# Two attention layers: 128-row and paired 64-row projections, values and first context earlier, two quads packed for the output projection

### What does this kernel compute?

```python
x = x + scan_block(group_norm(x))              # (4, 16, 16, 192); not touched
t = tokens(x)                                   # 4 images x 256 tokens x 192
t = t + attn(ln(t))                             # causal; 12 heads of 16
# attn: qkv = h @ W_attn + b; s = q @ k.T / 4, masked; softmax(s) @ v; @ W_proj + b
v = ln(t)
h = ln(v) * ln1_g + ln1_b
qkv = h @ in_w.T + in_b                         # 12 heads of 16, no mask
ctx = softmax(q @ k.T / 4) @ v_heads
v = v + ctx @ out_w.T + out_b
v = v + gelu(v @ mlp_w1 + b1) @ mlp_w2 + b2
t = t + v + moe(ln(v) * g + b)                  # 4 experts, top 2; not touched
```

### What does the change do?

In both layers:

- `hT` has its own buffer: 128 channels on 128 partitions, and the other 64 channels twice, on partitions 0 to 63 and 64 to 127. The weights are laid out to match.
- A projection is a matmul of 128 rows and one of 64 rows. The 64-row matmuls come in pairs (queries on rows 0 to 63, keys on rows 64 to 127; likewise the two token tiles of the values), with separate PSUM banks. VectorE copies the first keys, ScalarE the rest.
- The bank plan and TensorE's order are new, and the same for both layers: the values are projected after the first quad's exponential scores, the first quad's context comes before the third quad's maxima are turned. VectorE copies the values before it shifts the second quad's queries.
- Contexts of quads 0 and 1 are divided into the two halves of the slots of one block, and turned back and projected as one; quad 2 goes alone, into a buffer with zeros in the other half. The output projection has 2 parts in place of 3.
- In the second layer a core's own query tokens are picked by VectorE and ScalarE, in two scaled additions, in place of TensorE's matmuls.

The diff, cut to its core (`-` before, `+` after; TensorE's order of before is that of `attention` in the kernel above):

```diff
-        hT = xg
-        hT_own = conv[:, :].rearrange("p (c l) -> p c l", c=2)
-        cT = sp_three[:, 2, :].rearrange("p (q l) -> p q l", q=QUADS)
+
+        hT = sb("hT", [128, 2, TOKENS])
+        hT_own = sb("hT_own", [128, 2, TILE])
+        own_part = sb("own_part", [128, 2, TILE])
+        own_g = sb("own_g", [128, TILES, 2])
+
+        cT = sp_three[:, 2, 0:2 * TOKENS].rearrange("p (q l) -> p q l", q=2)
...
-        MAX_SLOT = ((0, 1), (2, 0), (0, 3))
-        EXP_SLOT = ((1, 2), (2, 0), (2, 3))
+        MAX_SLOT = ((0, 1), (3, 0), (0, 1))
+        EXP_SLOT = ((1, 2), (2, 3), (1, 2))
+        TURN_BANK = (2, 4, 1)
+        CONTEXT_BANK = (0, 1, 6)
+        PROJ_BANK = (7, 0)
...
+        def qk_bank(l, g, part):
+
+            return banks[:, (4, 6, 4)[g] + part, 0:TILE if l == 1 and part == 0 else TOKENS]
+
+        def turned(l, g):
+
+            return banks[:, TURN_BANK[g], 0:queries_of(l)]
+
+        def context_bank(g, tile):
+
+            return banks[:, CONTEXT_BANK[g], TILE * tile:TILE * (tile + 1)]
...
-                        for c in range(2):
-                            mm = nc.tensor.transpose(h_psum(c)[:, TILE * tl:TILE * (tl + 1)],
-                                                     h_tok[:, tl, HALF * c:HALF * (c + 1)], ident)
+                        nc.tensor.transpose(h_psum(0)[:, TILE * tl:TILE * (tl + 1)], h_tok[:, tl, 0:128], ident)
+                        at = slice(TILE * tl, TILE * (tl + 1))
+                        nc.tensor.transpose(h_psum(1)[0:64, at], h_tok[:, tl, 128:WIDTH], ident)
+                        mm = nc.tensor.matmul(h_psum(1)[64:128, at], h_tok[:, tl, 128:WIDTH], ident, start=True,
+                                              stop=True, tile_position=(0, 64), skip_group_check=True)
...
-                    if l == 1:
-
-                        pe.wait_ge(own_done, 1)
-                        for c in range(2):
-                            for tl in range(TILES):
-                                mm = nc.tensor.matmul(banks[0:HALF, 4 + c, 0:TILE], h_tok[:, tl, HALF * c:HALF * (c + 1)],
-                                                      own_ident[:, tl, :], start=(tl == 0), stop=(tl == TILES - 1))
-                        mm.then_inc(own_turned, 1)
...
+                    w_rest = w_qkv[l][:, QK_COLS + WIDTH:]
+
+                    def tokens_of(part):
+                        return hT_own if l == 1 and part == 0 else hT
+
+                    def project_first(g, part):
+
                         at = 128 * (2 * g + part)
-                        if n >= 2:
-                            pe.wait_ge(qk_copied[l], n - 1)
-                        tokens = hT_own if l == 1 and part == 0 else hT
-                        halves(qk_bank(l, n), lambda c: w_qkv[l][:, c, at:at + 128],
-                               lambda c: tokens[:, c, :]).then_inc(qk_done[l], 1)
-
-                    def values(tl):
-
-                        mm = halves(v_psum[:, tl, :], lambda c: hT[:, c, TILE * tl:TILE * (tl + 1)],
-                                    lambda c: w_qkv[l][:, c, 2 * QUADS * 128:])
-                        if tl == TILES - 1:
-                            mm.then_inc(v_done[l], 1)
+                        nc.tensor.matmul(qk_bank(l, g, part), w_qkv[l][:, at:at + 128], tokens_of(part)[:, 0, :],
+                                         start=True, stop=False, skip_group_check=True)
+
+                    def project_rest(g):
+
+                        for part in range(2):
+                            rows = slice(64 * part, 64 * (part + 1))
+                            mm = nc.tensor.matmul(qk_bank(l, g, part), w_rest[rows, 128 * g:128 * (g + 1)],
+                                                  tokens_of(part)[rows, 1, :], start=False, stop=True,
+                                                  tile_position=(64 * part, 0), skip_group_check=True)
+                        mm.then_inc(qk_done[l], 1)
+
+                    def project(g):
+
+                        for part in range(2):
+                            project_first(g, part)
+                        project_rest(g)
+
+                    def values():
+
+                        for tl in range(TILES):
+                            nc.tensor.matmul(v_psum[:, tl, :], hT[:, 0, TILE * tl:TILE * (tl + 1)],
+                                             w_qkv[l][:, QK_COLS:QK_COLS + WIDTH], start=True, stop=False,
+                                             skip_group_check=True)
+                        for tl in range(TILES):
+                            rows = slice(64 * tl, 64 * (tl + 1))
+                            mm = nc.tensor.matmul(v_psum[:, tl, :], hT[rows, 1, TILE * tl:TILE * (tl + 1)],
+                                                  w_rest[rows, QUADS * 128:], start=False, stop=True,
+                                                  tile_position=(64 * tl, 0), skip_group_check=True)
+                        mm.then_inc(v_done[l], 1)
...
+                    def quad_context(g):
+
+                        for tile in range(queries // TILE):
+                            if g == QUADS - 1:
+                                pe.wait_ge(p_done[l], 2 * g + tile + 1)
+                            mm = context(g, tile)
                         mm.then_inc(av_done[l], 1)
 
-                    def project_context(g, tl):
-
-                        return nc.tensor.matmul(banks[:, (6 + tl, 0)[l], 0:WIDTH],
-                                                cT[:, g, TILE * tl:TILE * (tl + 1)], w_o[l][:, g, :],
-                                                start=(g == 0), stop=(g == QUADS - 1), skip_group_check=True)
+                    def project_context(n, tl):
+
+                        return nc.tensor.matmul(banks[:, PROJ_BANK[tl], 0:WIDTH],
+                                                cT[:, n, TILE * tl:TILE * (tl + 1)], w_o[l][:, n, :],
+                                                start=(n == 0), stop=(n == 1), skip_group_check=True)
...
+                    pe.wait_ge(hT_done[l], 2)
+                    project_first(0, 1)
+                    if l == 1:
+                        pe.wait_ge(own_T_done, 1)
+                    project_first(0, 0)
+                    if l == 1:
                         pe.wait_ge(own_T_done, 2)
+                    project_rest(0)
+                    for part in range(2):
+                        project_first(1, part)
+                    pe.wait_ge(k0_copied[l], 1)
+                    pe.wait_ge(qk_copied[l], 1)
+                    max_scores(0)
+                    project_rest(1)
+                    project(2)
+                    pe.wait_ge(qk_copied[l], 3)
+                    hide_pair_if(3, maskq)
+                    pe.wait_ge(top_done[l], 1)
+                    hide_pair_if(0, maskq)
+                    turn_maxima(0)
+                    hide_if(3, maskk)
+                    max_scores(1)
+                    pe.wait_ge(qk_copied[l], 5)
+                    hide_pair_if(2, maskk)
+                    pe.wait_ge(q_shifted[l], 1)
+                    hide_if(2, maskk)
+                    exp_scores(0)
+                    pe.wait_ge(top_done[l], 3)
+                    values()
+                    pe.wait_ge(p_done[l], 1)
+                    hide_pair_if(1, maskq)
+                    pe.wait_ge(top_done[l], 4)
+                    hide_pair_if(0, maskq)
+                    pe.wait_ge(p_done[l], 2)
+                    turn_maxima(1)
+                    max_scores(2)
+                    hide_if(5, maskk)
+                    pe.wait_ge(v_copied[l], 1)
+                    hide_pair_if(3, maskk)
+                    pe.wait_ge(q_shifted[l], 2)
+                    hide_if(4, maskk)
+                    exp_scores(1)
+                    pe.wait_ge(top_done[l], 5)
+                    quad_context(0)
+                    turn_maxima(2)
+                    hide_pair_if(1, maskk)
+                    pe.wait_ge(p_done[l], 3)
+                    hide_pair_if(2, maskk)
+                    exp_scores(2)
+                    pe.wait_ge(p_done[l], 4)
+                    quad_context(1)
+                    quad_context(2)
+                    pe.wait_ge(loads[f"w_o{l}"], 16)
+                    keep_busy(4, banks[:, 4, 0:TILE])
+                    pe.wait_ge(ctx_done[l], 1)
+                    for tl in range(queries // TILE):
+                        project_context(0, tl)
+                    keep_busy(8, banks[:, 4, 0:TILE])
+                    pe.wait_ge(ctx_done[l], 2)
+                    for tl in range(queries // TILE):
+                        project_context(1, tl).then_inc(proj_done[l], 1)
+                    keep_busy((54, 8)[l], banks[:, 4, 0:TILE])
...
+                        dve.wait_ge(own_done, 1)
+                        link(nc.vector.tensor_scalar(own_part[:, 0, :], h_psum(0)[:, 0:TILE], own_g[:, 0, 0:1],
+                                                     h_b[:, 0:1], ALU.mult, ALU.add))
```

(105 more changed lines are left out.)

164 lines of the change are left out of this document (33 added, 131 removed).

### What does the profiler show before the change?

The page is one execution under the profiler, slowest core; times in us unless marked ns, Lnnn a source line. Parts: engine busy times, 40 slices in busy tenths (PEclk is TensorE's granted clock), DMA queues, the critical chain, the costliest instruction groups (busy, mean ns, idle before and its releaser), DMA issues.

```text
span 153.4 us, 3614 instructions; the slowest of 8 cores (152.0 to 153.4 us)
## 1 busy us (share of the span) xinstructions
PE 136.6 (89%) x1530; PEld 116.4 (76%) x1530; DVE 93.4 (61%) x204; ACT 59.2 (39%) x136; POOL 49.8 (32%) x53
## 2 busy tenths in 40 slices
PE   7687899798888877989999999799999898999993
PEld 7566689766666655678888888697777798999992
DVE  3564699999999999945606475872746305141211
ACT  3019857656444445501042534005256040453140
POOL 0350636666777776731330000039300103000000
PEclk9999999999999999999999999999999999999999
DMA  7799999999950000000000000000000000000000
GB/s 119 158 248 237 234 272 207 224 235 208 378 214 4 0 0 4 0 0 4 0 0 4 0 4 6 0 0 0 4 0 4 0 0 4 2 0 4 0 0 26
DMA packets 1986, 10.77 MB, mean 70 GB/s; under 512 B 353, under 2 KB 838, under 8 KB 1746
## 3 DMA queue, kind: packets, MB, share of 16 engines
q1 hardware_dynamic: 1970, 10.54, 27.8%
HBM read 10.45 MB, written 0.10 MB: 69 GB/s over the span
## 4 chain that ended last, share of the span: by engine, by line
PE 43%; DVE 8%; issue 6%; POOL 1%; POOLq 0%; ACT 0%; DVEq 0%
PE banks L451 15%; PE banks L682 6%; PE banks L446 5%; PE banks L861 5%; PE banks L720 2%; PE banks L712 2%; DVE states L1047 2%; PE banks L626 1%; PE banks L703 1%; PE banks L645 1%; DVE sp_three L1143 1%; DVE y_s L1140 1%; DVE y_s L1138 1%; PE banks L598 1%; PE banks L653 1%
## 5 line engine op out<-in xcount | busy, mean ns | idle before, releaser
L1467 POOL TENSOR_TENSOR states<-states,C_rows 128x1024 f32<-128x1024 f32 x11 | 26.2, 2384 | 11.7 <-DVE states L1047 10.2
L446 PE MATMUL banks<-warm 128*128 128x128 bf16 x420 | 28.1, 225 | 1.3 <-DVE warm L914 1.0
L446 PEld LDWEIGHTS banks<-warm 128*128 128x128 bf16 x420 | 25.9, 101 | 3.4 <-issue 1.0
L1047 DVE TENSOR_TENSOR_SCAN states<-sp_three,banks 128x512 f32<-128x512 f32 x24 | 27.9, 1206 | 0.3 <-ACT sp_three L1327 0.3
L529 PEld LDWEIGHTS banks<-parts,slot_store 128*128 128x128 f32 x192 | 23.9, 190 | 5.3 <-issue 5.3
L529 PE MATMUL banks<-parts,slot_store 128*128 128x256 f32 x192 | 26.4, 290 | 1.1 <-ACT sp_three L1327 0.8
L1327 ACT ACTIVATE sp_three<-banks,a_neg 128x255 f32<-128x255 f32 x48 | 18.8, 474 | 17.0 <-PE banks L529 17.0
L1111 DVE TENSOR_REDUCE slot_store<-banks 128x2 fp32r<-128x512 f32 (+1 forms) x18 | 9.9, 597 | 10.7 <-PE banks L682 10.7
L1424 POOL TENSOR_TENSOR norm_rstd<-norm_var,half 128x2 f32<-128x2 f32 (+1 forms) x5 | 3.6, 720 | 37.3 <-DVE norm_var L910 37.3
L1040 DVE TENSOR_TENSOR banks<-banks,B_rows 128x512 f32<-128x512 f32 x24 | 15.4, 690 | 0.0
L451 PE MATMUL banks<-fT,w_up 96*128 96x128 f32 x120 | 14.5, 277 | 0.0
(11 more groups left out here) (198 smaller groups left out, 188.4 us busy)
## 6 DMA issues: line engine op xcount, KB each, us to landing
w_up<-w_up_dram SPq DMA_DIRECT2D x1, 2880.0 KB, 32.1
w_dn<-w_dn_dram SPq DMA_DIRECT2D x1, 2880.0 KB, 38.1
w_qkv<-w_qkv_dram SPq DMA_DIRECT2D x2, 720.0 KB, 16.1
rows_of<-rows_of_dram SPq DMA_DIRECT2D x1, 770.0 KB, 12.1
w_o<-w_o_dram SPq DMA_DIRECT2D x2, 288.0 KB, 17.0
consts<-consts_dram SPq DMA_DIRECT2D x1, 474.0 KB, 8.0
second<-second_dram SPq DMA_DIRECT2D x1, 459.0 KB, 6.2
xT<-xT_dram SPq DMA_DIRECT2D x1, 192.0 KB, 2.8
```

What stands on the lines that cost most here:

```text
L446: nc.tensor.matmul(where, warm[:, :], warm[:, :], start=True, stop=True, skip_group_check=True)
L1047: nc.vector.tensor_tensor_scan(state[g % HELD][:, order], decays[g % 2][:, order], now[:, order], 0.0, ALU.mult, ALU.add).then_inc(scan_do ...
L1467: nc.gpsimd.tensor_tensor(now[:, :], now[:, :], C_rows[:, :], ALU.mult).then_inc(cmul_done, 1)
```

### What were the times without the change?

| | before |
|---|---|
| time, median of 3 runs | 154.35 us (154.19 to 154.96) |
| time of the profiled execution | 155.19 us |
| its span, slowest of 8 cores | 153.4 us (152.0 to 153.4) |
| TensorE matmul (PE) busy | 136.6 us (89%) |
| TensorE weight load (PEld) busy | 116.4 us (76%) |
| VectorE (DVE) busy | 93.4 us (61%) |
| ScalarE (ACT) busy | 59.2 us (39%) |
| GpSimd (POOL) busy | 49.8 us (32%) |
| granted TensorE clock, all cores | 1.00 |

### What happened to the run time?

New time over old: 0.9968, so close to no change.

| | before | after |
|---|---|---|
| time, median of 20 runs | 154.56 us (154.08 to 155.05) | 154.12 us (153.76 to 154.44) |
| ratio | | 0.9968 (95% interval 0.9956 to 0.998) |
| profiled execution, its span | 155.19, 153.4 us | 154.43, 152.6 us (150.9 to 152.6) |
| PE matmuls, busy | 136.6 us | 134.9 us |
| PE weight loads, busy | 116.4 us | 111.0 us |

The change is faster by 0.3%, some 0.5 us (0.0032 x 154.56), where 3.2 us were forecast from the same kernel's 154.56 (3.0 from the 154.35 known then). The granted clock is 1.00 in both profiles, so the difference lies in the order and the amount of work.

What follows compares the result with a forecast made beforehand. Both attentions were taken to lie wholly on the chain that sets the end, with TensorE rarely idle in the middle and a serial VectorE stretch last. Gains 0.5 + 1.2 + 0.2 + 1.1 = 3.0 us: 154.35 to 151.4, range 150.2 to 153.4.

Steps and rivals of the forecast that it cites:

- the tails: Ends of both attentions, after the last exponentials: 1.2 us less in layer one, 1.1 us less in layer two.
- the third matmul: Turning of the tokens, layer one: the added matmul of each turn was to cost 0.2 us.
- I count only 0.5 us of gain up to the last scores of layer one: Layer one up to its last scores: projection and values savings, less turn cost and maxima delayed by context and values, leave 0.5 us.
- a quarter off the projections: Layer one's six projections: a full matmul plus half an overlapped pair each, three quarters of about 5.7 us, 1.4 us less.
- The middle is about even: Middle of the second layer's attention, its loop over the quads: about as long as before, no gain or loss counted.
- The early context: First quad's context, placed ahead of maxima that VectorE waits for: counted with the values against layer one's gain, leaving 0.5 us.
- only one narrow quad is left at the end: End of layer two, 2.6 us: one narrow quad in place of two handled together after waiting, 1.1 us less.
- The own tokens: Layer two: own-token matmuls of 1.04 us go, VectorE's picking takes about the same time, 0.2 us gained.
- The way to a slower end: Both layers: pairs don't overlap (2.5 us back), values and context delay each later quad by 1.5 us; 155.4 us, slower 0.06.

### Why was the prediction wrong?

The forecast was 151.4 us, 3.0 us less, in a range of 150.2 to 153.4; the measured time is 154.12 us, ratio 0.9968. The direction was right and the time lies outside the range.

**The main cause of the small gain is that the tails' saving, 3.11 us, was spent elsewhere: 1.64 us on turning the tokens and 1.06 us in the loops over the quads.** By a tail is meant what lies between the end of the last exponential scores and the residual addition, by a loop what lies between the first scores and that end; the tokens are turned ahead of it. With the added turning matmul, which puts the last 64 channels a second time on partitions 64 to 127, left out and nothing else changed the kernel took 152.85 us (ratio to the kernel before 0.9856, against 0.9968 for the change). With only the new tail put into the kernel before it took 153.53 us (0.9894): the two attentions were 1.44 us shorter, against 0.31 with the whole change.

- **The turn was the term mis-sized most.** The prediction counted 0.2 us for the third matmul, in the first layer only. From the first normed tile to the copy of the turned tokens the time rose from 1.18 to 2.01 us, and in the second layer from 1.19 to 2.00. 0.2 us is what one of the four transposes in their row of 0.71 us comes to. But it is an ordinary fp32 matmul, two entries in the trace, that writes to the upper half of the columns, one for each of two token tiles, and weight loading stood idle for 0.20 and 0.17 us ahead of and behind each. With it left out both stretches were 1.20 us.
- **"I count only 0.5 us of gain up to the last scores of layer one" failed in its sign.** From the first normed tile to the last scores that layer took 1.11 us more (17.66 to 18.77): 0.83 in the turn, 0.26 in the loop, which grew from 13.22 to 13.48 us, and 0.02 between. TensorE's stretch of work is not the loop's length: the loop is a round trip of scores, maxima, turn, addition, scores and exponentials, and in these runs work left out counted where it stood ahead of a ready result.
- **The work saved was itself mis-sized.** The prediction took a pair of 64-row matmuls for the price of one full matmul and so a quarter off the projections: 1.4 us off queries and keys in layer one, 0.4 off the values. The overlap holds, but a pair between 128-row matmuls took 0.63 us where a full one took 0.53, with weight loading idle for 0.33 us at each passage. Along the chain of waits queries and keys went from 5.68 to 4.93 us and the values from 1.41 to 1.38, so 0.8 us were saved and not 1.8.
- **"The middle is about even" in the second layer** was wrong by 0.80 us (9.14 to 9.94), the larger part of the loops' loss. The new order puts quad 2's whole projection ahead of the first turn, where it held back maxima that were ready by 0.60 and 0.62 us. With 1.06 and 0.85 us of that projection left out the loops fell by 0.52 and 0.50 us and the kernel took 153.36 us. With 0.92 us left out of the values instead, the loops fell only by 0.09 and 0.17 us, and the time stayed (0.9964). Of the second layer's 0.80 us some 0.3 remain (9.44 against 9.14). By the timelines they come in with quad 2's first scores, which now stand behind the values and the second turn: with that part of the projection left out they start 5.70 us behind the layer's first scores, 4.91 before, and the third turn waits for their maxima. No run put them back to show it.
- **The early context was suspected and is innocent.** The prediction let it weigh against the loop. Moved behind the last exponential scores it left the loops at 13.46 and 9.94 us, and the tails grew by 0.87 and 0.64: it had filled a wait for VectorE's maxima.
- **The tails were forecast in the right direction, but low:** 1.2 and 1.1 us in the prediction, 1.89 and 1.22 measured. Packing alone, in the kernel before, gives 1.02 and 0.42; moving the early context costs 0.87 and 0.64, which is most of the rest. In the second layer the reason given, that only one narrow quad is left at the end, is worth 0.8 us there (2.63 to 1.81 from the last context's transposition to the addition), but with packing alone only 0.42 of it reached the tail. That the 1.1 came near the 1.22 is in part luck: the early context, which the prediction credits in the first layer only, brings the larger share.
- **The own tokens**, picked by VectorE and ScalarE in place of TensorE, were to bring 0.2 us; from the copy of the turned tokens to the first scores of the second layer, which holds the new projections too, it is 0.08 us more (3.13 to 3.21).
- **The way to a slower end** that was named rested on pairs that don't overlap, and on values and context that delay each later quad. The pairs do overlap, the context costs the loops nothing, and with 0.92 us of the values' work left out in each layer the loops gave back 0.26 us in all; the delay came from the turn and from quad 2's projection.

### What carries over to other kernels?

A saving on the busiest engine was worth, here, what it moved the next ready result: before counting one, ask at each turn of the loop which operand was there first, and whether the shorter work stood in front of it. Price an added matmul by its kind and its neighbours, not by the shortest row of the same line; the one added here cost 0.4 us a tile (0.81 for two), while a transpose beside it takes under 0.2 (0.71 for four). Where two kinds of matmul alternate, price the passages between them too. Where a change has parts, the part that only shortens a serial tail can be taken alone.

### What did the runs show of the hardware that was not expected?

**A gap for TensorE can cost its clock, core by core.** With the first quad's context moved behind the last exponential scores, and no work taken out, two to five of the eight cores showed a mean granted clock of 0.987 to 0.989 in each of nine executions. The changed kernel as it stands kept 0.998 or more on all cores in all its 20 timed executions. In the profile the fall, from the level of 2.4 GHz to that of 1.2 GHz, lies in the second layer, behind the wait that the early context had filled: on core 6 matmuls filled 0.90 us of the 2 us from 114 us, in which the fall began (0.83), and the granted clock was 0.50 from 116 to 118 us. Core 5 ran the same program and kept 1.00.

With the 128-row part of the values left out one core fell in three of ten executions. In the profile core 6 had a granted clock of 0.50 from 114 to 120 us. Matmuls had filled 3.19 us of the 4 us from 108 us, at 1.00, and 1.66 of the next 2 us, in which the fall began (0.80). Core 3 of that execution, with nearly the same work (3.19 and 1.54 us), kept 1.00. From the second layer's first scores to its residual addition core 6 took 15.35 us and core 3 13.42, so the fall cost 1.93 us. That leaving out work caused it is not shown: on the same chip the kernel before had one or more cores at 0.978 or lower in 4 of 18 executions, and the changed kernel was not run beside them.

The Trainium skill says under "TensorE: Matmul & The Clock Gate", What's actually happening, that the gate's window runs free and isn't tied to the kernel's start; that cores with the same work differ agrees with it, though no run here shows the window itself.

Also new to me: 0.33 us of idle weight loading at each passage between 128-row and 64-row matmuls of 256 columns, and 0.17 to 0.20 us around a matmul on the upper columns. A 64-row pair took 0.63 us between 128-row matmuls, and 0.44 us behind another pair (1.14 for two, 0.70 for one).
